# A graph layer's weight product in tile order, and an earlier trigger for the next layer's root weight

**Profiler page.** The page is one execution under the profiler, slowest core; times in us unless marked ns, Lnnn a source line. Parts: engine busy times, 40 slices in busy tenths (PEclk is TensorE's granted clock), DMA queues, the critical chain, the costliest instruction groups (busy, mean ns, idle before and its releaser), DMA issues.

```text
span 454.8 us, 6200 instructions
## 1 busy us (share of the span) xinstructions
PE 438.6 (96%) x2226; PEld 274.3 (60%) x2226; DVE 346.3 (76%) x736; ACT 243.7 (54%) x428; POOL 42.9 (9%) x59
## 2 busy tenths in 40 slices
PE   8999999899997899999999999999998999999997
PEld 3334554443432346768776866677465788888885
DVE  5999996899999968688779657675759695866212
ACT  5999994676897617543345436544534623511210
POOL 3240000024223011000010000010000000000000
PEclk9999999999999999999999999999999999999999
DMA  7997347426699859978099766777973550000002
GB/s 254 415 398 176 110 174 308 179 93 219 235 380 353 295 206 332 409 272 345 11 372 404 295 246 251 275 252 267 375 199 115 225 186 1 1 0 2 0 3 92
DMA packets 18090, 99.22 MB, mean 218 GB/s; under 512 B 2959, under 2 KB 3599, under 8 KB 7567
## 3 DMA queue, kind: packets, MB, share of 16 engines
q1 hardware_dynamic: 13191, 72.72, 43.4%
q0 software_dynamic: 4000, 25.18, 15.1%
q10 hardware_dynamic: 864, 0.86, 0.6%
HBM read 93.50 MB, written 5.25 MB: 217 GB/s over the span
## 4 chain that ended last, share of the span: by engine, by line
PE 70%; DVE 12%; DMA 8%; issue 8%; ACT 1%; POOL 0%; DVEq 0%; POOLq 0%
PE bank L1371 15%; PE sbank L1703 10%; PE bank L1716 6%; PE sbank L1357 6%; PE sbank L1427 6%; PE bank L1608 5%; DMA bring<-in_basis 4%; PE bank L1688 4%; PE sbank L1567 3%; PE bank L1450 3%; DMA wring<-in_weights 3%; PE bank L1357 3%; PE bank L1513 2%; PE sbank L1337 2%; PE sbank L1490 2%
## 5 line engine op out<-in xcount | busy, mean ns | idle before, releaser
L839 DVE TENSOR_SCALAR cnt<-iota_row,edge_f 128x512 bf16<-128x512 f16 x132 | 41.4, 350 | 0.4 <-PE sbank L1427 0.4
L1357 PE MATMUL sbank<-bring,attw 120*32 120x512 f32 x336 | 41.0, 599 | 0.1
L1427 PE MATMUL sbank<-cnt,adjT 128*128 128x512 bf16 x132 | 30.6, 380 | 0.3
L466 ACT ACTIVATE stat<-stat,eps 128x1 f32<-128x1 f32 x32 | 9.4, 294 | 39.3 <-DVE stat L858 39.3
L576 ACT ACTIVATE adjT<-distance,edge_w,edge_f 128x128 bf16<-128x128 bf16 x61 | 29.2, 479 | 1.4 <-PE sbank L1427 1.4
L1281 DVE SCALAR_TENSOR_TENSOR y_lo<-sbank,gate,y_hi 128x512 fp32r<-128x512 f32 x16 | 11.8, 750 | 22.6 <-ACT y_hi L765 22.5
L497 ACT ACTIVATE s<-bank,colsb 128x512 f32<-128x512 f32 x24 | 16.4, 687 | 21.8 <-PE bank L1371 21.8
L1427 PEld LDWEIGHTS sbank<-cnt,adjT 128*128 128x128 bf16 x132 | 12.3, 98 | 21.7 <-DVE cnt L839 6.4
L529 ACT ACTIVATE distance<-iota_row,edge_f 128x128 bf16<-128x128 f16 x61 | 24.3, 400 | 1.8 <-DVE edge_f L905 0.4
L1371 PE MATMUL bank<-hT_hi,w_hi 128*128 128x512 f32 x64 | 25.3, 395 | 0.0
L1371 PE MATMUL bank<-hT_hi,w_lo 128*128 128x512 f32 x64 | 24.9, 390 | 0.0
(11 more groups left out here) (250 smaller groups left out, 1092.5 us busy)
## 6 DMA issues: line engine op xcount, KB each, us to landing
bring<-in_basis SPq DMA_DIRECT2D x59, 1024.0 KB, 9.8
wring<-in_weights POOLq DMA_DIRECT2D x8, 1024.0 KB, 10.0
landing<-in_weights POOLq DMA_DIRECT2D x4, 1024.0 KB, 5.1
w_scratch<-stage SPq DMA_DIRECT2D x16, 256.0 KB
hT<-in_weights POOLq DMA_DIRECT2D x4, 1024.0 KB, 9.1
qkw<-w_scratch POOLq DMA_DIRECT2D x2, 2048.0 KB, 7.9
rring<-in_rows POOLq DMA_DIRECT2D x12, 256.0 KB, 8.5
wring<-in_basis SPq DMA_DIRECT2D x2, 1024.0 KB, 12.9
```

Of the source, the lines that this page charges most:

```text
L839: dve.tensor_scalar(hot_s[:, n % HOT, :], iota[:, :], src_f[:, n:n + 1], None, ALU.is_equal).then_inc(sem("hot_ready"), 1)
L1357: mm = pe.matmul(unit_bank(b)[32 * j:32 * j + 32, :], attw[0:KB, u // UNITS, g, :], unit_place(u)[0:KB, j, :], start=(g == 0), stop=(g == ...
L1427: pe.matmul(bank[7][:, :], hot_d[:, n % HOT, :], hot_s[:, n % HOT, :], start=(n == 0), stop=(n == ECH - 1)).then_inc(sem("hot_used"), 1)
```

**Timings so far.**

- measured, median of 3: 457.75 us
- profiled execution, its own time: 456.62 us
- span of its trace: 454.8 us
- TensorE busy: 438.6 us, 96%
- VectorE busy: 346.3 us, 76%
- ScalarE busy: 243.7 us, 54%
- DMA, over the span: 218 GB/s
- chain that ended last, shares: PE 70%, DVE 12%, DMA 8%, issue 8%

**Task.**

```python
def _L2_gnn_ref(X, W, b, edge_index):
    ...
    norm = dinv[src] * dinv[dst]
    H = X @ W
    msgs = H[src] * norm[:, None]
    out = jax.ops.segment_sum(msgs, dst, num_segments=N) + b
    return jnp.where(out >= 0, out, NEG_SLOPE * out)

def rgcn_gate_layer(x, row, col, edge_type, basis, att, gate_w, root, bias):
    w = jnp.einsum('rb,bio->rio', att, basis)
    ...
    agg = jax.ops.segment_sum(msg, row, num_segments=x.shape[0])
    return agg + x @ root + bias
...
h = jnp.maximum(_layernorm(x, axis=-1), 0.0)
x = x + _L2_gnn_ref(h, L2_gnn_W, L2_gnn_b, edge_index)
h = jnp.maximum(_layernorm(x, axis=-1), 0.0)
x = x + _L3_gnn_ref(h, edge_index, edge_type_2, ...)
```

**Modification.** The wait ahead of the load of `root1` is for the four tiles of the last convolution's product (`c2_1_psum`) instead of the four tiles of the residual sum after it (`x5`). The aggregation layer's weight stage goes through its sixteen pairs of tile and inner block in the order `BY_TILE` (`[(c, k) for c in range(C) for k in range(C)]`) instead of the default `IN_PAIRS`.

```diff
              "c2_1": ("weight_parts", 7 * C), "gcn": ("weight_parts", 8 * C),
-             "root1": ("x5", C), "root2": ("c2_1_psum", C)}
+             "root1": ("c2_1_psum", C), "root2": ("c2_1_psum", C)}
...
                 pe.wait_ge(sem("x5"), C)
-                parts_stage("gcn", hT_parts, "agg2", "gcn_psum", t_major=False)
+                parts_stage("gcn", hT_parts, "agg2", "gcn_psum", order=BY_TILE, t_major=False)
```

**Effect.** The kernel needs nearly the same time, 0.34% less.

The changed kernel takes 456.25 us (median of 15 runs) against 458.12 us for the kernel before (15 runs). The ratio is 0.9966, 95% interval 0.9949 to 0.9982: a gain of 0.34%, between 0.2% and 0.5%. By that ratio the gain is 1.6 us.

What follows compares the result with a forecast made beforehand. The prediction took the kernel to be bound there by the root weight's load, then VectorE, not TensorE. Of 3.5 us won at VectorE some 1.1 is lost, leaving 457.75 - 2.4 = 455.35 us; predicted 455.4, range 454.4 to 456.9.

Steps and rivals of the forecast that it cites:

- The cause of the wait before: Aggregation weight stage: root weight's 13.03 us load, then ScalarE's and VectorE's splits until 344.30 us, hold the chain, not TensorE.
- The part of the gain that is lost at the turned tile: VectorE starts 3.5 us earlier, but some 1.1 us is lost waiting for the first tile TensorE turns after 48 matmuls.
- Both halves are needed: Aggregation weight stage: first tile ends at 339.3 us in tile order, about 341.3 in pair order, so the order matters too.
- The cost of the earlier megabyte: Basis units issued from 317 us share memory with the early load; TensorE might wait some 3 us; not in the sum.
- the way to a slower kernel: TensorE waits some 3 us for a basis unit, aggregate starts that much later: about 458.7 us; slower given 0.04.
- The 13 us of the load: Root weight's load, issued at about 316 us, takes the same 13 us as before and lands near 329.
- The relation weight's load: Keeps its issue at 348.62 us, takes 8 us, is in by 356.6, before ScalarE wants it at about 358.7.
- The sum: Whole kernel: 457.75 - 2.4 = 455.35 us, predicted as 455.4 us.
- The downstream term: Chain behind the turned tile (three tiles, turns, root products, weight of the relations) moves 2.4 us earlier.

**Why the prediction was right, and where it was not.**

The main cause of the measured outcome is that the load of the relational layer's root weight, which set the end of the chain, lands 19.6 us sooner (5.6 instead of 25.1 us after the last convolution's matmuls), so that ScalarE's split of it starts 3.9 us sooner and directly behind the aggregate; and that its megabyte takes back part of this from TensorE upstream. The stretch from the aggregation layer's weight stage to the relational layer's first weight product fell from 29.37 to 26.74 us, a gain of 2.63; the stretch ahead of it grew from 20.56 to 21.59, a loss of 1.03. The difference, 1.60 us, is close to the gain of 0.34% (1.6 us) that was measured. With only a quarter of the weight loaded at the same moment the loss vanished (20.57 us) and the gain stayed (26.74), and the kernel took 455.42 us. With the whole weight loaded 8.7 us later it was the same (20.56 and 26.74), and the kernel took 455.6 us.

**The cause of the wait before, right.** The forecast said that not TensorE held the stage, but the load, behind it ScalarE's and VectorE's split, and behind that the first finished tile. With the load issued earlier and nothing else changed, the time was 0.9971 of the time before; with the order of the matmuls changed and the load left where it was, 0.9997 of it. After the change it is TensorE that holds the stage: its 48 matmuls stand ahead of the first turned tile.

**The part of the gain that is lost at the turned tile, right in kind.** The forecast took 3.5 us at VectorE (by its own rows 3.6), 1.1 of them lost because TensorE turns the first tile only after its 48 matmuls, and 2.4 left. Counted from the stage's start, VectorE read the first tile 4.50 us sooner, idled 1.77 us for the turned one, and 2.63 us were left. Counted from the last convolution's matmuls, it read the first tile 3.47 us sooner, just as forecast, but TensorE and so the turned tile were 1.03 us late, and 1.60 us were left. In all four kernels with a new trigger VectorE takes the turned tile 12.25 to 12.35 us after the stage's start, against 14.90 before, whatever it had won ahead of it.

**"Both halves are needed", wrong.** The forecast reckoned that pair order would finish the first tile too late. It does finish it later: VectorE reads it 5.10 us after the stage's start in pair order and 3.18 in tile order. But the same sum had a wait behind it, for the turned tile, that both orders reach at the same time (12.35 and 12.27 us after the start). The step held two statements that don't go together, and the second should have been applied to the first: whatever VectorE wins ahead of a wait is lost in it. At full clock the early load alone gave 456.49 us in 7 executions and the full change 456.20 in 13 of another session, so a small effect of the order isn't excluded, but none is seen in the stretches behind it (26.80 and 26.74 us).

**The cost of the earlier megabyte, the term that was missing.** The sum had zero for it and named it only as the way to a slower kernel: some 3 us of waiting, and 458.7 us (455.35 + 3 is 458.35). In the trace it costs 1.03 us: two waits for basis data of 0.90 and 1.29 us, of which about half is taken back further down. The trace before had what the term needed. The first of these units had its data 1.1 us before its use (issued at 317.12 us, landed at 322.6, used at 323.70), the second only 0.1 us (landed at 327.7, used at 327.83). The root weight is 1,024 KB, and an estimate from the 381 to 407 GB/s of those microseconds is 2.7 us of the DMA engines' time. A megabyte that takes so much ahead of these loads would make TensorE wait at both units; the landings moved by 2.1 us each. The Trainium skill's page "DMA: Bandwidth & Descriptors", section "Queues, rings and completion order", states that each DMA engine goes round-robin between the queues that it has work for, a packet at a time. By that rule a load on GpSimd's queue is not put behind the units of SyncE's queue but between them. The trace before agrees: there the root weight was issued at 328.09 us, 3.3 us behind a unit's load on the other queue, and landed at 341.1, 0.9 us ahead of it.

**The 13 us of the load, wrong but without weight.** The forecast took the load's duration from the old place, where it stood in a full queue of transfers. At the new place it took 5.2 us. Either way it was in before ScalarE was ready.

**The relation weight's load, right.** It was to keep its issue behind the 48 matmuls and still be in time: it was issued 12.10 us after the stage's start (12.07 before), and ScalarE did not wait for it.

**The sum.** The forecast was a gain of 2.4 us; 1.6 were measured. The downstream term was 0.23 us too small (2.63), the missing upstream term is 1.03, and together they are the difference of 0.8. The measured 456.25 us lies between the 454.4 and 456.9 that were given because the range had room for the missing term; the sum did not have it.

**What to carry to other kernels.**

Moving a load earlier has two sides: what it frees at its old place, and which transfers it meets at its new one. Look there for a consumer that is fed just in time: take the landing of each of its loads from the trace, and the slack up to its use. Here that slack was 1.1 and 0.1 us, and the load moved ahead of them took 2.1 us of it. In this kernel a trigger 8.7 us later, behind seven basis units, keeps all of the gain (26.74 us) and pays none of the cost (20.56 us). When two parts of a change both speed up an engine that then waits for another, count only what passes that wait: 1.9 us of earlier start at VectorE were worth nothing at the next wait.

**What the runs showed of the hardware.**

A load's time from issue to landing says as much about its neighbours as about its size: the root weight of 1 MB took 5.2 us when it was issued into idle DMA engines (share in use 0.00 from 319.7 to 321.7 us) just ahead of a burst, 5.1 us with the early trigger alone, and 13.0, 13.7 and 13.3 us in the kernel before, with the tile order alone and with the later trigger, all three issued in the middle of the burst. With 256 KB at the early place it took 5.3 us, no less than the megabyte. Why a quarter of the bytes took as long stays open.

TensorE's clock fell by half for some microseconds in single executions, and at more than one place. In the trace of the tile order alone TensorE stood idle for 2.22 us behind the weight stage; within the first microsecond after it took up work the granted clock went to 0.50, the 1.2 GHz level, and the sixteen short matmuls of two basis units took 3.56 us instead of 1.92. In the trace of the full change it fell at 149 us, in the second of two waits for basis data of 1.03 and 1.31 us; in the kernel before the same two waits (1.03 and 1.29 us) stand, and the clock stayed. So these idle times can cost the clock in one execution and not in the next. Windows of the trace of the tile order alone:

```profile
352.00:353.00 1.00, 0.00 (x0) 0.00 (x0) 0.94 (x3) 0.72 (x1) 0.91 (x2) 1.00 0.03 8
353.00:354.00 1.00, 0.85 (x8) 0.58 (x12) 0.97 (x2) 0.10 (x1) 0.00 (x0) 0.94 1.33 246
354.00:355.00 1.00, 1.00 (x8) 0.22 (x4) 0.97 (x3) 0.45 (x2) 0.00 (x0) 0.50 0.78 295
...
358.00:360.00 2.00, 2.00 (x10) 1.65 (x9) 1.93 (x7) 1.38 (x3) 0.00 (x0) 1.00 0.91 385
```

The full change shortens the idle time behind the weight stage: in its trace no wait is recorded ahead of the first turned tile, where the kernel before idled 1.52 us. Whether it also makes such falls rarer wasn't settled: half of the 34 executions of the kernel before had a mean clock of 0.996 or less, 2 of 15 of the full change in an earlier session, and 4 or 5 of 11 or 12 in each of the four experiments, three of which have the idle time shortened too. Four of the six traces have a fall between 140 and 160 us, where the program is the same in all, so the change can't be the reason for those. At full clock the gain of the full change is 1.45 us (457.65 and 456.20 us, of two sessions), so the clock isn't needed to explain it.
